# Expert tiles of a first set of records placed inside the pipeline's drain

**Profiler page.** One profiled execution on the slowest core, in us unless ns is written; L12 is line 12 of the kernel. 1 busy time (PEld: TensorE's weight loads), 2 busy tenths in 40 slices (PEclk: granted clock), 3 DMA queues, 4 the chain that ended last, 5 costly groups with the idle time before them and its releaser, 6 DMA issues.

```text
span 677.4 us, 18134 instructions
## 1 busy us (share of the span) xinstructions
PE 575.4 (85%) x6364; PEld 472.0 (70%) x6364; DVE 442.8 (65%) x1325; ACT 409.8 (60%) x915; POOL 397.2 (59%) x506
## 2 busy tenths in 40 slices
PE   3888889999889999999898899898937999999900
PEld 2766668777777777777777787676726788888800
DVE  4535677868778788788687787864333565656615
ACT  2455687787677787787776766553300666666600
POOL 5657754555547677677676665652464266666643
PEclk9579999999999999999999999999977999999965
DMA  7400422321412423323224233217211232323247
GB/s 206 150 20 2 118 52 75 123 56 73 126 39 102 111 64 112 96 69 122 77 77 127 53 100 111 63 50 219 64 43 57 55 91 84 91 85 91 68 157 243
DMA packets 54510, 63.07 MB, mean 93 GB/s; under 512 B 12978, under 2 KB 47794, under 8 KB 53906
## 3 DMA queue, kind: packets, MB, share of 16 engines
q1 hardware_dynamic: 48294, 49.59, 25.3%
q0 software_dynamic: 4544, 9.38, 4.1%
q10 hardware_dynamic: 1584, 2.95, 1.2%
HBM read 35.74 MB, written 28.64 MB: 95 GB/s over the span
## 4 chain that ended last, share of the span: by engine, by line
PE 39%; DVE 17%; issue 16%; POOL 14%; ACT 7%; DMA 5%; SPq 1%; ACTq 0%; DVEq 0%; POOLq 0%
POOL slots L552 4%; PE pOA L1330 3%; PE pTA L1452 3%; PE pSA L1452 3%; POOL pa L622 2%; PE pSB L1452 2%; PE pSA L1278 2%; PE pTB L1452 2%; DVE mxb L985 2%; PE pOA L1463 2%; PE pOB L1463 2%; DMA q<-qst 2%; DVE mxa L1024 2%; ACT ptb L753 2%; PE pTB L1289 2%
## 5 line engine op out<-in xcount | busy, mean ns | idle before, releaser
L622 POOL TENSOR_TENSOR pa<-pa,mxa 128x512 f32<-128x512 f32 x64 | 66.8, 1044 | 81.7 <-DVE mxa L1024 81.5
L666 POOL DMA_INDIRECT ysl<-yo,dst x78 | 75.7, 970 | 58.1 <-DVE yo L1168 41.5
L753 ACT ACTIVATE ptb<-pTB 128x512 f32<-128x512 f32 x128 | 76.7, 599 | 46.6 <-PE pTB L1289 46.4
L630 POOL TENSOR_TENSOR pa<-pa,rca 128x512 f32<-128x512 f32 x64 | 66.9, 1046 | 58.9 <-DVE rca L1044 57.3
L1034 DVE TENSOR_REDUCE sma<-pa 128x8 f32<-128x512 f32 x64 | 43.8, 684 | 54.2 <-ACT pa L749 54.2
L552 POOL DMA_INDIRECT slots<-rec,slot x64 | 64.9, 1014 | 15.8 <-issue 13.9
L781 ACT ACTIVATE pta<-pTA 128x512 f32<-128x512 f32 x64 | 39.0, 609 | 36.0 <-PE pTA L1371 35.0
L985 DVE TENSOR_REDUCE mxb<-pSB 128x2 fp32r<-128x512 f32 x64 | 43.7, 683 | 20.6 <-PE pSB L1254 20.5
L749 ACT ACTIVATE pa<-pa 128x512 f32<-128x512 f32 x64 | 40.5, 632 | 26.2 <-POOL pa L622 26.2
L1289 PE MATMUL pTB<-q,kbd 100*128 100x256 f32 x256 | 54.6, 295 | 0.8 <-ACT ptb L753 0.8
L1142 DVE COPY xs<-pG 128x256 f32<-128x256 f32 x39 | 16.6, 425 | 53.5 <-PE pG L1445 53.5
(11 more groups left out here) (231 smaller groups left out, 1717.6 us busy)
## 6 DMA issues: line engine op xcount, KB each, us to landing
slots<-sel_dram SPq DMA_DIRECT2D x16, 1040.0 KB
kbd<-kst SPq DMA_DIRECT2D x128, 48.0 KB, 2.1
q<-qst SPq DMA_DIRECT2D x64, 96.0 KB, 2.2
xt<-slots SPq DMA_DIRECT2D x39, 130.0 KB, 2.2
xch<-x_ch_dram SPq DMA_DIRECT2D x4, 512.0 KB, 6.9
xt<-x_tok_dram SPq DMA_DIRECT2D x16, 128.0 KB, 2.3
xch<-t SPq DMA_DIRECT2D x16, 128.0 KB, 5.6
fw<-f_dram SPq DMA_DIRECT2D x1, 2048.0 KB, 9.1
```

The costliest lines, as they stand in the source:

```text
L622: pool.tensor_tensor(pa[:, u, :, :], pa[:, u, :, :], mxa[:, u % 2, :].unsqueeze(2).to_broadcast([128, 8, WIN]), ALU.subtract).then_inc(sa_ ...
L630: pool.tensor_tensor(pa[:, u, :, :], pa[:, u, :, :], rca[:, b, :].unsqueeze(2).to_broadcast([128, 8, WIN]), ALU.mult).then_inc(sa_nrm, 1)
L666: pool.indirect_dma_start(ysl, bass.IndirectOffsetOnAxis(ap=dst[:, t % YB, n:n + 1], axis=0), yo[:, t % YB, n, :], None).then_inc(y_dma[t ...
L753: a.activation(ptb[:, h % PTBUFS, :, :], pTB[:, :].rearrange("p (a b) -> p a b", a=2), ACT.Exp).then_inc(st_exp, 1)
```

**Old kernel.**

| | before |
|---|---|
| median of three runs | 679.51 us |
| the profiled execution's own time, its span | 677.4 us |
| the three timed runs | 679.51, 678.94 and 682.58 us |
| PE (TensorE) busy | 575.4 us, 85% |
| DVE (VectorE) busy | 442.8 us, 65% |
| ACT (ScalarE) busy | 409.8 us, 60% |
| POOL (GpSimd) busy | 397.2 us, 59% |
| row scatter `ysl` on POOL | 78 of 970 ns |

**Reference program.**

```python
x = x + window_attention(group_norm(x))          # 16 heads of 32, windows of 64 tokens
t = tokens(x)
t = t + attention(layer_norm(t))                 # 8 heads of 16
u = layer_norm(t)
val, idx = top_k(u @ router_w.T + router_b, 2)   # 2 of 8 experts per token
w = softmax(val)
h1, h2 = split(u @ fc1_w[e].T + fc1_b[e])        # 256 hidden each
y = (silu(h1) * h2) @ fc2_w[e].T + fc2_b[e]
t = t + sum of w * y over the two experts
```

**Modification.** The records are split into a set of the first 10 images (up to 27 tiles) and a set of the last 6 (up to 19): 46 tiles in place of 39. The first set's table is made in iteration 15, its validity masks in iteration 16, and its tiles run inside steps of iterations 16 to 21 as `BESIDE` lists them. On TensorE, a tile's hidden products stand ahead of the step's own work, and its other products behind. The fillers of those iterations are gone. All tiles use one PSUM bank per product (`pOA`, `pSA`, `pM`, `pG`) where they took two in turn. The first five groups are loaded and joined while the second set's tiles run. Buffers of attention are laid out anew, so that the weights can be loaded in iteration 15.

```diff
+SPLIT = 10
+def most_tiles(images):
+    return (TOPK * TOK * images - E) // TS + E
+SET_TILES = (most_tiles(SPLIT), most_tiles(B - SPLIT))
+SET_FIRST = (0, SET_TILES[0])
+NT = sum(SET_TILES)
...
-GATHER_AWAKE = 32
+GATHER_AWAKE = 16
+JOIN_FIRST = 33
+JOIN_LAG = 3
+BESIDE = {16: (6,), 17: (1, 3, 5, 7), 18: (0, 1, 2, 3, 4, 5, 6, 7), 19: (0, 1, 2, 3, 4, 5, 6, 7), 20: (0, 2, 4, 6), 21: (0, 2)}
...
+def beside(i, n):
+    if n not in BESIDE.get(i, ()):
+        return []
+    return [sum(len(BESIDE[j]) for j in BESIDE if j < i) + BESIDE[i].index(n)]
...
 # TensorE
+            def tile_hidden(t):
+                if t < NT:
+                    if t == 0:
+                        pe.wait_ge(oa_ev, B * AU)
+                        pe.wait_ge(sb_max, (B - 2) * BU)
+                    pe.wait_ge(e_w, t + 1)
+                    pe.wait_ge(e_x, t + 1)
+                    wait(pe, e_sil, t)
+                    hidden(t, 0, pOA, e_h1)
+                    wait(pe, e_gat, t)
+                    hidden(t, 2, pSA, e_h2)
+            def tile_rest(t):
+                if t + 1 < NT and t + 1 != SET_FIRST[1]:
+                    turn_tokens(t + 1)
+                if 0 <= t - 1 < NT:
+                    projected(t - 1)
+                if 0 <= t - 2:
+                    turn_rows(t - 2)
...
                 for n in range(8):
                     if A is not None and M is not None and Bm is None:
                         keep_awake(pSB, 1)
-                    if G is None and Bm is not None and M is not None:
-                        if n > 0 or A is None:
-                            pe.wait_ge(g_ev, B * GU)
-                            keep_awake(pG, 2)
-                    elif A is None and R is not None and (T is not None or n in (3, 5)):
-                        keep_awake(pG, 4)
+                    for t in beside(i, n):
+                        tile_hidden(t)
                     if Bm is not None:
...
+                    if K is not None and K.j in (SPLIT - 1, B - 1) and n == 0:
+                        count(0 if K.j < SPLIT else 1)
+                    if M is not None and M.j == B - 1 and n == 2:
+                        turn_tokens(0)
+                    for t in beside(i, n):
+                        tile_rest(t)
...
 # VectorE, at the end of step n (table and use_of_tiles as before, for one set)
+                    if K is not None and K.j == SPLIT - 1 and n < 7:
+                        table(0, n)
+                    if K is not None and K.j == SPLIT and n == 1:
+                        use_of_tiles(0)
...
+                    for t in beside(i, n):
+                        tile(t)
+                    if K is not None and K.j == B - 1 and n == 1:
+                        for part in range(1, 7):
+                            table(1, part)
...
 # GpSimd, at the end of step n
+                    for t in beside(i, n):
+                        if t >= 3:
+                            rows_depart(t - 3)
...
 # VectorE, after the pipeline
+            use_of_tiles(1)
+            tokens(SET_FIRST[1])
+            for t in range(SET_FIRST[1], NT + 2):
+                tile(t)
+                if JOIN_FIRST + JOIN_LAG <= t < JOIN_FIRST + JOIN_LAG + len(SET_GROUPS[0]):
+                    join(t - JOIN_FIRST - JOIN_LAG)
+            for g in SET_GROUPS[1]:
+                join(g)
```

More of the change, by code:

```diff
@@ L201, in hybrid_kernel, with sf @@
         with ExitStack() as first:
[L202 to L207, removed]
-        fw = sb("fw", [128, E, WT])
-        sb("room", [128, 4 * NCH * TOK + 2 * NWIN * H0 * D0 - E * WT])
-        wvs = q0[:, 0, 0:2, :].rearrange("p a b -> p (a b)")
-        w1s = q0[:, 1, 0:2, :].rearrange("p a b -> p (a b)")[:, 0:W1COLS]
+            def sf(name, shape, dt=f32):
+                return first.enter_context(nc.sbuf_tensor(name, shape, dt))
@@ new lines, in hybrid_kernel, with of_image @@
+            k0, q0, v0 = [], [], []
+            def of_image(p):
+                k0.append(sf(f"k0_{p}", [128, NCH, TOK]))
+                q0.append(sf(f"q0_{p}", [128, NCH, TOK]))
+                v0.append(sf(f"v0_{p}", [128, NWIN, 2, NCH, 2, D0]))
+            of_image(0)
+            w0h = sf("w0h", [C, 2 * NCH * 128], f32r)
+            w0l = sf("w0l", [C, 2 * NCH * 128], f32r)
+            wvh = sf("wvh", [C, H0 * D0], f32r)
+            wvl = sf("wvl", [C, H0 * D0], f32r)
+            of_image(1)
@@ new lines, in hybrid_kernel @@
+        yt = sb("yt", [128, 2, TS])
+        yo = sb("yo", [128, YB, NS, C])
+        dst = sb("dst", [128, YB, NS], u32)
+        dsf = sb("dsf", [128, NS])
+        total = sb("total", [128, E])
+        cnt = sb("cnt", [128, E])
+        over = sb("over", [128, E, MAXT])
+        tiles_e = sb("tiles_e", [128, E])
+        sums_e = sb("sums_e", [128, E, E])
+        ends_e = sb("ends_e", [128, E])
+        past = sb("past", [128, SET_TILES[0], E])
+        pastn = sb("pastn", [128, SET_TILES[0], E])
@@ new lines, in hybrid_kernel @@
+        of_e = sb("of_e", [128, NT])
+        begun = sb("begun", [128, NT])
+        within = sb("within", [128, NT])
+        first_row = sb("first_row", [128, NT])
+        own = sb("own", [128, SET_TILES[0], E])
+        ownn = sb("ownn", [128, SET_TILES[0], E])
+        left = sb("left", [128, NT])
+        valid = sb("valid", [128, NT, NS])
+        unused = sb("unused", [128, NT, NS])
+        t_row = sb("t_row", [128, NT], mybir.dt.int32)
+        t_exp = sb("t_exp", [128, NT], mybir.dt.int32)
@@ L343, in hybrid_kernel @@
         y_dma = [sem(f"y_dma{n}") for n in range(YB)]
-        y_in = [sem(f"y_in{n}") for n in range(NGRP // 2)]
+        y_in = [sem(f"y_in{n}") for n in range(1 + (B - SPLIT) * TOK // GRP)]
         o_dma = sem("o_dma")
@@ L370, in pipeline, with rows_landed, lists_landed, loaded @@
             for i in range(-2, B + 6):
-                iteration(*peeled(i))
+                iteration(i, *peeled(i))
                 if after is not None:
                     after(i)
-        def rows_landed(eng):
+        def rows_landed(eng, s):
             for b in range(YB):
-                eng.wait_ge(y_dma[b], 16 * NS * ((NT - 1 - b) // YB + 1))
+                eng.wait_ge(y_dma[b], 16 * NS * len(range(b, SET_FIRST[s] + SET_TILES[s], YB)))
+        def lists_landed(eng, s):
+            for p in range(RBUFS):
+                eng.wait_ge(slot_dma[p], 4 * 16 * len(range(p, (SPLIT, B)[s], RBUFS)))
+        SET_GROUPS = (range(0, SPLIT * TOK // GRP), range(SPLIT * TOK // GRP, NGRP))
+        def loaded(g):
+            return (0, 32 * len(SET_GROUPS[0])) if g in SET_GROUPS[0] else (g - len(SET_GROUPS[0]) + 1, 32)
+        def joined(eng, g):
+            if g in SET_GROUPS[0]:
+                eng.wait_ge(o_odd, g + 1)
+            elif g % 2:
+                eng.wait_ge(o_odd, len(SET_GROUPS[0]) + (g - len(SET_GROUPS[0])) // 2 + 1)
+            else:
+                eng.wait_ge(o_even, (g - len(SET_GROUPS[0]) - 1) // 2 + 1)
+        def slots_cleared(J):
+            return J.half * 16 + (16, 32)[J.par == 0]
         def projection(J, use):
@@ L440, in iteration @@
                 if A is not None:
-                    wait(sp, z_slot[A.par], A.half * 16)
+                    if A.j == 0:
+                        sp.dma_start(slots[NULL_ROW:NULL_ROW + TS, :].rearrange("(a r) c -> a (r c)", a=2),
+                                     zeros_d[0:TS * ROW // 2].partition_broadcast(2)).then_inc(z_slot[0], 16)
+                    wait(sp, z_slot[A.par], slots_cleared(A) - 16)
                     sp.dma_start(slots_v[:, A.j:A.j + 1, :].rearrange("e b n -> e (b n)"),
                                  zeros_d.partition_broadcast(E)).then_inc(z_slot[A.par], 16)
[L445 to L469, removed]
+                if A is not None and A.j == B - 1:
+                    sp.wait_ge(g_ev, B * GU)
+                    sp.wait_ge(sa_mm, (B - 1) * AU)
+                    sp.wait_ge(oa_mm, (B - 1) * AU)
                     sp.dma_start(fw[:, :, 0:4 * 128], f1.rearrange("p (e k) -> p e k", e=E)).then_inc(d_fw, 16)
@@ L474, in after @@
                       .then_inc(d_fw, 16)
[L476 to L494, removed]
@@ L495, in _ @@
-            for g in range(NGRP):
-                sp.wait_ge((o_even, o_odd)[g % 2], g // 2 + 1)
-                sp.dma_start(out_v[g], yc[:, 0, g, :].rearrange("p (s c) -> p s c", c=C)).then_inc(o_dma, 16)
+                if A is None and R is not None and R.j == B - 4:
+                    sp.wait_ge(t_drow, 1)
+                    lists_landed(sp, 0)
+                    for t in range(XB):
+                        gather(t)
+                for n in range(8):
+                    if R is not None and n == 2:
+                        sp.wait_ge(r_t, R.j + 1)
+                        sp.dma_start(res2[:, R.cols(TOK)], t2[:, :, :].rearrange("p s c -> p (s c)")).then_inc(res_dma, 16)
+                    if M is not None and n == 6:
+                        sp.wait_ge(m_klo, M.j + 1)
```

(259 more changed lines are left out.)

309 lines of the change are left out of this document (83 added, 226 removed).

**Predicted.** Chains between engines were taken to hold iterations 16 to 21, and TensorE to pace the expert tiles after them. Terms: 61 + 3 - 59 - 10 = -5 us from 679.5, about 673 us, range 652 to 692.

**Outcome.** New time over old: 1.0463, so slower.

The changed kernel takes 712.38 us (median, 710.05 to 716.51) where the kernel before takes 679.23 us (678.63 to 682.58) beside it: 1.0463 times as long, 95% interval 1.0400 to 1.0526, about 33 us slower. The profiled execution after took 714.05 us, its span is 712.2 us; before, the span was 677.4 us.

The account below looks back on a forecast made before the run.

Parts of the forecast that it names:

- So a step costs a tile plus its own products: Iterations 16 to 21: hidden products, the step's own matmuls and remaining tile products stand in one fixed order, so costs add.
- the drain: Pipeline's end, iterations 16 to 21, held by chains between engines: about 133 us instead of 72, 61 more.
- Iterations 16 to 20 were put at 123 us: First five of the six iterations put at about 133 us together: 20, 25, 33, 30, 15, then 10 for iteration 21.
- give 28 us back at most: TensorE's fillers from 428 us on, 94 matmuls: their 28.2 us could at most go to the tiles' 82 us.
- most of the moved work would come back as a longer drain: Iterations 16 to 21: 61 us more, against 59 us for the tiles that leave the tail.
- seven more tiles, 21 us: Two lists round up to 46 tiles, which adds 21 us of TensorE.
- The first set's table and its use: Iterations 15 and 16: VectorE's busy time there grows by about 3 us.
- The tail: Expert tiles paced by TensorE, then joins and output: 20 of 39 tiles leave, 59 us; joins and load save about 10.
- the 3.1 us assumed: Time of each of the 19 tiles left in the tail, with one bank per product, instead of 3.03 us.
- The strongest way to be slower: None of the tiles' 82 us in iterations 16 to 21 is hidden: about 695 us; slower had chance 0.25.

**Why the prediction was wrong.**

The forecast was a gain of 5 to 6 us, 673 us; the kernel takes 712 us, 33 us more than before.

**The main cause: ScalarE's table loads.** Putting tiles, which use Silu, between steps of attention and routing, which use Exp, makes ScalarE change its table up to twice a step. 23 loads (`ACT_TABLE_LOAD`) of 1.283 us, 29.5 us, stand in iterations 16 to 19; none stood there before, when all Exp came ahead of all Silu. With Identity in place of Silu, so that no load is needed and the nonlinearity is left out, the ratio to before fell from 1.0463 to 1.0133, about 22 us of the 33, and the kernel took 694 us. The Trainium skill, page "ScalarE: Activation LUTs", section "Table sets: the hidden batching unit", gives the rule: "Batch activation calls by **set**, not by function." The trace agrees: a load stands at each of the 23 changes between Exp and Silu in these iterations. The Trainium skill, same page, section "What ACT_TABLE_LOAD costs", states about 1283 ns for the load, and the trace agrees with 1283 ns; it adds a drain to about 2.66 us per switch, but here the load starts within 0.02 us of the end of the activation before it and the next activation 1.29 to 1.31 us after the load's start, and the measurement decides.

**The step that failed.** "So a step costs a tile plus its own products" priced each step of the drain by TensorE alone; ScalarE had no term. In iteration 18 ScalarE was busy 35.6 of 39.2 us and set the pace. The kernel before already had Exp in attention and routing and Silu in the tiles, all on ScalarE; the forecast did not look at the order of functions on it. Iterations 16 to 20 were put at 123 us and took 153.7 us, 31 us more; without loads they took 133.9 us. Iteration 21 is not part of the miss: up to the tail's first hidden product it took 21.7 us instead of 17.8, 4 us more where 5 had been forecast.

**The fillers.** The forecast counted the 28 us of TensorE's fillers as time that tiles could have ("give 28 us back at most"; 25.4 us of it stand in iterations 16 to 21) and put nothing for the clock. With them gone, its mean fell from 1.00 to 0.84, 0.72 and 0.83 in iterations 15 to 17. Removed from the kernel before alone, they cost 0.7% (0.2 to 1.2%), 4.6 us. Put back into the changed kernel, iterations 15 to 17, they gained about 6 us, within the uncertainty, and nothing measurable once the loads were gone (694.1 us without them, 691.6 us with them). Nor did they always hold the clock: in that last kernel iteration 15 still stood at 0.84. They are a minor part.

**How much is hidden.** That most of the moved work would come back as a longer drain was right, and the size was near: with Identity in place of Silu and the fillers back, so with neither loads nor a low clock, iterations 16 to 20 took 130.9 us. That is 63.6 us more than before for 25 tiles, which at 3.03 us are 75.8 us, so only 12 us were hidden where 20 had been assumed (123 us). TensorE was then busy 25.8 of 25.8 us in iteration 19. Splitting the records also cost seven more tiles, 21 us, which the forecast had counted. The change does not pay even without the main cause: that kernel was still at 1.0127 (1.0026 to 1.0229). Its trace is 11 us longer than the one before (688.7 against 677.4 us), about 16 us from the 5 us of gain that were forecast; the 8 us that were not hidden are half of that, and the tail, iteration 15 and the time ahead of it add some 3 us each. What each of these comes from was not tested.

**The table.** The first set's table and its use, work for VectorE, were put at 3 us in iterations 15 and 16. Iteration 15 alone, with no tile in it, grew by 5.3 us, and VectorE's busy time there from 21.2 to 26.6 us. With the fillers back and the clock at 1.00 the iteration still took 28.9 us instead of 26.2; with fillers and Identity, at 0.84, it took 32.2 us. The weights' 3 MB are loaded in the same stretch (DMA share 0.62 instead of 0.30); how much of the rest is theirs was not separated. The iteration also began 3.4 us later than before (415.77 against 412.39 us); in the traces of the changed kernel and its variants it begins between 412.0 and 417.6 us, and why it varies is open.

**The tail.** Where nothing held them up, tiles on single banks took 3.03 us, and 3.08 us beside the joins, near the 3.1 us assumed. From the first hidden product to the end, 64 us were saved where 69 had been forecast. Of the 5 us, 3.7 stand at the first early join: the load of the finished groups took 10.18 us, VectorE waited for it in program order, and two neighbouring copies of tokens stood 6.7 us apart (656.04 and 662.75 us) instead of 3.0.

**The opposite case.** The strongest way to be slower was named as 695 us with nothing hidden. That the kernel without the loads took 694 us is in part chance: some 9 us of the tiles in iterations 16 to 20 were hidden after all, and losses in the tail and around iteration 15 took their place. The loads themselves were not in it, nor in the range, which ended at 692 us.

**What to carry to other kernels.**

Before work is put between the steps of another stage, list for every engine which functions both parts use in what order, ScalarE's tables above all, and count the switches: two functions that alternate cost two loads a step, 2.6 us here. Then ask whether the slack is real: fillers are not free time, and a stage whose gaps are filled by TensorE-bound tiles soon runs at TensorE's pace. Splitting a routed set rounds each list up, so count the added tiles first.

**What was not expected of the hardware.**

Every load took the same 1283 ns, in both directions, and Copy and Identity ran without a load after either function. Not every load cost its whole time: against the kernel with Identity in place of Silu, iteration 18 was 6.3 us longer for 11 loads, 14.1 us, since TensorE alone was busy 30.9 of the 32.9 us that it took there, while iteration 17 was 8 us longer for 8 loads, 10.3 us. TensorE's clock fell although the engine had been busy most of the time; by stages of the kernel after:

```profile
440.00:450.00 10.00, 6.92 (x54) 5.63 (x55) 9.47 (x21) 5.89 (x12) 7.43 (x11) 0.86 0.41 96
450.00:460.00 10.00, 9.26 (x51) 8.21 (x52) 5.60 (x18) 3.78 (x8) 3.22 (x5) 0.50 0.36 86
```

It had been busy 6.92 of 10 us, and then worked 10 us at 0.50, the 1.2 GHz level, busy 9.26 of them with 51 products where 54 had taken 6.92 us. And the clock mattered less than it looks: when the kernel before lost its fillers, iterations 17 and 18, at 0.59 and 0.64, became only 1.5 and 0.5 us longer, less than iterations 15 and 16 at 0.88 and 0.85 (2.2 and 2.6 us).
